# Attention loop of a Perceiver layer: the running maximum over keys is folded by VectorE block transposes and ScalarE partition moves instead of TensorE transposes

## The diff under test

The two groups of four TensorE transposes go, and with them `misc` and `top_col_s`. The fold now runs as follows, with step numbers within the unit:

- Step 14, VectorE, at the head of the step: a transpose of `top` in 32x32 blocks (16 blocks in the free dimension, on each of the four groups of 32 partitions) into `limit`, and a reduction over the 32 innermost elements into `tops[:, 0, :]` [128, 16].
- Step 14, ScalarE, ahead of the score copy: three copies of [32, 16] that bring the groups of partitions 32.., 64.. and 96.. beside the first, on partitions 0 to 31.
- Step 15, VectorE, at the head: a reduction of [32, 16 x 4] to `highest[0:32]`.
- Step 15, ScalarE, ahead of the score copy: three copies of [32, 16] from there to the other groups of partitions.
- Step 16, VectorE, at the head: a block transpose of `highest`, broadcast 32 times, into `limit` [128, 512].
- Line 958 reads `limit` in SBUF in place of `misc` in PSUM, from step 17 on as before.

```diff
-                    if (f := k.unit(KT + 1)):
-                        r, u = f
-                        pe.wait_ge(maxed, (KT - 1) * (unit(r, u) + 1))
-                        wait(pe, shifted, KT * (unit(r, u) - 1))
-                        for q in range(4):
-                            m = pe.transpose(misc[:, u, q, :], top[:, q * P:(q + 1) * P], ident[:, :])
-                        m.then_inc(top_turned, 1)
-                    if (f := k.unit(KT + 3)):
-                        r, u = f
-                        pe.wait_ge(top_col, unit(r, u) + 1)
-                        for q in range(4):
-                            m = pe.transpose(misc[:, u, q, :], top_col_s[:, q:q + 1].broadcast_to([P, P]), ident[:, :])
-                        m.then_inc(top_spread, 1)
...
+                    if (f := k.unit(KT + 1)):
+                        r, u = f
+                        act.wait_ge(top_folded, unit(r, u) + 1)
+                        for n in range(1, 4):
+                            act.activation(tops[0:SQ, n, :], tops[n * SQ:(n + 1) * SQ, 0, :], ACT.Copy).then_inc(top_brought, 1)
+                    if (f := k.unit(KT + 2)):
+                        r, u = f
+                        act.wait_ge(top_col, unit(r, u) + 1)
+                        for n in range(1, 4):
+                            act.activation(highest[n * SQ:(n + 1) * SQ, :], highest[0:SQ, :], ACT.Copy).then_inc(top_shared, 1)
...
+                    if (f := k.unit(KT + 1)):
+                        r, u = f
+                        v.wait_ge(maxed, (KT - 1) * (unit(r, u) + 1))
+                        wait(v, shifted, KT * (unit(r, u) - 1))
+                        v.transpose(limit[:, u], top[:, :]).then_inc(top_turned, 1)
+                        v.wait_ge(top_turned, unit(r, u) + 1)
+                        wait(v, top_col, unit(r, u))
+                        v.tensor_reduce(tops[:, 0, :], limit[:, u].rearrange("p (j i) -> p j i", i=SQ), AX_X, ALU.max
+                                        ).then_inc(top_folded, 1)
                     if (f := k.unit(KT + 2)):
                         r, u = f
-                        v.wait_ge(top_turned, unit(r, u) + 1)
+                        v.wait_ge(top_folded, unit(r, u) + 1)
+                        v.wait_ge(top_brought, 3 * (unit(r, u) + 1))
                         wait(v, top_spread, unit(r, u))
-                        v.tensor_reduce(top_col_s[:, :], misc[:, u], AX_X, ALU.max).then_inc(top_col, 1)
+                        v.tensor_reduce(highest[0:SQ, :], tops[0:SQ, :, :].rearrange("p n j -> p j n"), AX_X, ALU.max
+                                        ).then_inc(top_col, 1)
+                    if (f := k.unit(KT + 3)):
+                        r, u = f
+                        v.wait_ge(top_col, unit(r, u) + 1)
+                        v.wait_ge(top_shared, 3 * (unit(r, u) + 1))
+                        v.wait_ge(top_folded, unit(r, u) + 1)
+                        v.transpose(limit[:, u].rearrange("p (j i) -> p j i", i=SQ),
+                                    highest[:, :].unsqueeze(2).broadcast_to([P, UQ // SQ, SQ])).then_inc(top_spread, 1)
...
-                        v.tensor_tensor(s[0:n, u, t, :], s[0:n, u, t, :], misc[0:n, u], ALU.subtract
+                        v.tensor_tensor(s[0:n, u, t, :], s[0:n, u, t, :], limit[0:n, u], ALU.subtract
                                         ).then_inc(shifted, 1)
```

More of the change, by code:

```diff
@@ L557, in _ @@
                 v.wait_ge(normed, KT)
+SQ = 32
 SLOTS = 2 * KT
@@ L683, in attend @@
         top = sb("top", [P, UQ], F32)
-        top_col_s = sb("top_col_s", [P, 4], F32)
+        tops = sb("tops", [P, 4, UQ // SQ], F32)
+        highest = sb("highest", [P, UQ // SQ], F32)
+        limit = sb("limit", [P, 2, UQ], F32)
         turned, rnow = cx.turned, sb("rnow", [P, KT], F32)
@@ L688, in attend @@
         acc = ps("acc", [P, 2, DC, UQ])
-        misc = ps("misc", [P, 2, 4, P])
         raw_in = [sem(f"raw_in{t}") for t in range(KT)]
@@ L699, in attend @@
         scored, copied, maxed = sem("scored"), sem("copied"), sem("maxed")
-        top_turned, top_col, top_spread = sem("top_turned"), sem("top_col"), sem("top_spread")
+        top_turned, top_folded, top_brought, top_col, top_shared, top_spread = (
+            sem("top_turned"), sem("top_folded"), sem("top_brought"), sem("top_col"), sem("top_shared"), sem("top_spread"))
         shifted, expd, p_high, p_low = sem("shifted"), sem("expd"), sem("p_high"), sem("p_low")
```

## What the kernel has to compute

```
x: (16, 64, 256)   context: (16, 1601, 256)   16 heads of 64
ctx = layernorm(context);  q = layernorm(x) @ Wq;  k, v = split(ctx @ Wkv)
sim  = einsum('bhid,bhjd->bhij', q, k) * 64 ** -0.5
attn = softmax(sim, axis=-1)                  # over the 1601 keys
out  = einsum('bhij,bhjd->bhid', attn, v)
x    = x + out @ Wo
```

## Where the time went without the edit

| | us |
|---|---|
| median of 3 runs | 1774.45 (1774.0 to 1775.4) |
| the profiled execution | 1775.78 |
| its span in the trace | 1774.0 |
| TensorE matmul busy, share of span | 94% |
| VectorE busy, share of span | 83% |
| ScalarE busy, share of span | 70% |

### One profiled run, no edit

One profiled execution on the slowest core, in us unless ns is written; L12 is line 12 of the kernel. 1 busy time (PEld: TensorE's weight loads), 2 busy tenths in 40 slices (PEclk: granted clock), 3 DMA queues, 4 the chain that ended last, 5 costly groups with the idle time before them and its releaser, 6 DMA issues. The chain is left out here.

```text
span 1774.0 us, 32001 instructions
## 1 busy us (share of the span) xinstructions
PE 1672.3 (94%) x9230; PEld 1381.8 (78%) x9230; DVE 1471.5 (83%) x2944; ACT 1238.8 (70%) x2238; POOL 198.9 (11%) x190
## 2 busy tenths in 40 slices
PE   6899999999999999999999999999989549999995
PEld 4678888888888888888888888887556339999995
DVE  6799999899999999899998999888546548888882
ACT  4677877878778787777877877876425336777772
POOL 0000000000000000000000000004002251223222
PEclk9999999999999999999999999999999869999997
DMA  7822231222312222222222223011751067777751
GB/s 280 315 70 80 64 92 56 75 78 65 89 56 82 74 80 77 65 79 73 77 71 80 64 78 108 26 36 60 257 183 71 31 216 223 226 206 229 225 168 21
DMA packets 178722, 199.82 MB, mean 113 GB/s; under 512 B 23504, under 2 KB 138464, under 8 KB 178656
## 3 DMA queue, kind: packets, MB, share of 16 engines
q1 hardware_dynamic: 173568, 192.94, 34.8%
q0 software_dynamic: 5088, 6.07, 2.1%
HBM read 153.98 MB, written 44.99 MB: 112 GB/s over the span
## 5 line engine op out<-in xcount | busy, mean ns | idle before, releaser
L918 ACT ACTIVATE s<-score,rnow 128x512 f32<-128x512 f32 (+1 forms) x416 | 286.8, 689 | 248.5 <-PE score L147 244.3
L145 PE MATMUL score<-qsh,tl 128*128 128x512 f32 (+1 forms) x832 | 331.7, 399 | 7.2 <-DVE tl L995 5.7
L146 PE MATMUL score<-qsl,th 128*128 128x512 f32 (+1 forms) x832 | 326.3, 392 | 0.0
L145 PE MATMUL acc<-ph,cl 128*128 128x512 f32 (+1 forms) x832 | 324.7, 390 | 1.4 <-DVE pl L964 1.4
L147 PE MATMUL score<-qsh,th 128*128 128x512 f32 (+1 forms) x832 | 325.9, 392 | 0.0
L146 PE MATMUL acc<-pl,ch 128*128 128x512 f32 (+1 forms) x832 | 324.3, 390 | 0.0
L147 PE MATMUL acc<-ph,ch 128*128 128x512 f32 (+1 forms) x832 | 324.1, 390 | 0.0
L958 DVE TENSOR_TENSOR s<-s,misc 128x512 f32<-128x512 f32 (+1 forms) x416 | 281.2, 676 | 9.3 <-PE misc L869 8.0
L964 DVE TENSOR_TENSOR pl<-s,ph 128x512 fp32r<-128x512 f32 (+1 forms) x416 | 286.0, 688 | 2.1 <-ACT ph L896 1.9
L896 ACT ACTIVATE ph<-s 128x512 fp32r<-128x512 f32 (+1 forms) x416 | 259.1, 623 | 6.3 <-PE acc L147 6.1
L901 ACT ACTIVATE s<-s 128x512 f32<-128x512 f32 (+1 forms) x416 | 258.5, 621 | 2.4 <-DVE s L958 2.4
(11 more groups left out here) (251 smaller groups left out, 2910.1 us busy)
## 6 DMA issues: line engine op xcount, KB each, us to landing
raw<-in_ctx_in SPq DMA_DIRECT2D x192, 128.0 KB, 2.1
turned<-in_turned_in SPq DMA_DIRECT2D x48, 512.0 KB, 3.7
wr<-in_W SPq DMA_DIRECT2D x45, 512.0 KB, 5.3
queries_scratch<-stage SPq DMA_DIRECT2D x32, 512.0 KB, 3.8
qr<-queries_scratch SPq DMA_DIRECT2D x64, 256.0 KB, 3.5
outputs_scratch<-o SPq DMA_DIRECT2D x64, 256.0 KB, 2.9
at<-outputs_scratch SPq DMA_DIRECT2D x16, 1024.0 KB, 8.1
wr<-in_Wg SPq DMA_DIRECT2D x15, 1024.0 KB, 7.1
```

Source lines behind the costliest of these rows:

```text
L145: pe.matmul(out, wl, mh, start=first, stop=False, **more)
L146: pe.matmul(out, wh, ml, start=False, stop=False, **more)
L918: act.activation(s[0:n, u, t, :], score[0:n, slot(0, u, t) % 2, :], ACT.Copy, scale=rnow[0:n, t:t + 1]).then_inc(copied, 1)
```

## Measured

New time over old: 0.9858, so faster.

| us | before | after |
|---|---|---|
| median of 4 runs | 1774.93 (1774.00 to 1779.11) | 1749.47 (1747.37 to 1754.31) |
| the profiled execution | 1775.78 | 1754.31 |
| its span | 1774.0 | 1752.6 |

The changed kernel takes 0.9858 of the time (95% interval 0.9834 to 0.9882): 25.5 us less. The forecast was 1745.5 in a range of 1741 to 1765. The profiled execution of the changed kernel happens to be its longest, so the traces differ by 21.4 us only. Runs of one kernel spread by some 3 to 5 us either way.

The account below looks back on a forecast made before the run. TensorE was taken to bound the kernel; from the profiled 1775.78 us, 32 x 0.93 saved and 1.0 lost at the ends gave 1747.0, or 1745.5 against the median of 1774.45, in a range of 1741 to 1765.

Parts of the forecast that it names:

- TensorE is the bound and its two groups cost 0.93 us a unit; new floor 35.5.: Attention loop: TensorE waits for nothing; removing its transposes, 0.47 and 0.46 us, takes a unit from 36.43 to 35.5.
- VectorE needs 34.95 us a unit: VectorE in the loop: 33.5 us occupied, less 0.60, plus 0.60, 1.20, 0.11 and 0.14; 0.55 below TensorE's 35.5.
- Rival 1: VectorE becomes the bound at 1.14 us a block transpose, deciding from 0.87: 36.03 us a unit, 1762.5 us; chance 0.13.
- rival 2: VectorE's block transposes take four passes, 2.22 us each: 38.2 us a unit, 1831 us; chance 0.10 together with Rival 3.
- the estimate of 1.24 us and 1769 us: Skill's 311 ns per 128x128 bf16 block transpose, four for 512 columns: VectorE would need 36.2 us a unit.
- Three copies 0.35 us on ScalarE: ScalarE's partition copies, steps 14 and 15: 0.35 us per three, 0.7 a unit, at most 0.6 end to end; not binding.
- Score copy put back: Line 918 on ScalarE, behind the first three copies, is delayed about 0.3 us; TensorE needs that bank two steps later.
- Rival 3: VectorE–ScalarE handovers hold VectorE one 2.72 us step a unit: 1814 us, sign turning at 1.48; chance 0.10 together with rival 2.
- Rival 4: TensorE's matmuls don't close up, the step being held by VectorE or ScalarE at the old pace: 1774 us; chance 0.03.
- Line 958 reads `limit` in SBUF: nothing: VectorE's subtraction reading SBUF instead of PSUM costs nothing more, since line 976 reads two SBUF tiles in the same 0.60.
- The ends of the loop, 1 us: First unit's ScalarE copies and some 1.3 us more of VectorE in the last unit: 1 us lost for both together.
- 1741 to 1750 that it gave TensorE's floor: Time span of the main forecast, TensorE at its floor: ends at nothing or doubled, a group 0.44 to 0.50 us; chance 0.72.

Follow-up runs that it names:

- after_again: The changed kernel itself, nothing altered, run again later beside its variants on one chip: 1754.42 us, 0.9875 of the kernel before.
- psum: Changed kernel with the second block transpose writing the limits to a PSUM bank, from which the subtraction reads: 1751.41 us, 0.9864 of before.
- both: Changed kernel with the limits in PSUM and the first unit's score copy ahead of normalising and the partition copies: 1750.30 us, 0.9859 of before.
- first: Changed kernel with ScalarE's score copy ahead of normalising and the partition copies in steps 14 and 15 of the first unit: 1751.66 us, 0.9862.

## Looking back

### Why the prediction was right, step by step

- *TensorE is the bound and its two groups cost 0.93 us a unit; new floor 35.5.* Right: 35.489, and back to 36.420 with eight idle transposes. (The distance of its matmuls is 1.13 / 5 = 0.226 rather than 0.227 us by the rows shown, and 1747.0 less 1.3 is 1745.7, not 1745.5; nothing hangs on either.)
- *VectorE needs 34.95 us a unit.* Right. While it caught up a delay at the start of the loop, two units of its fold lay 204.84 - 135.09 = 69.75 us apart, 34.9 each. Its parts are off by 0.1 together, all the same way: 0.63 a transpose against 0.60, 0.18 for the small reduction against 0.14, 0.11 for the dependence as taken. In steady state it waits 5.7 us in 500, 0.4 a unit, and at three places, where one was named.
- *Rival 1 (1.14 us a transpose), rival 2 (four passes).* Refuted by the 0.63 us. Their turning points hold: a pace set by VectorE from about 0.55 us more, and a unit at two transposes more (1.47 us) within 0.04 us of the old one, where 1.48 was worked out.
- The Trainium skill's figure (VectorE: DVE Perf Modes, The three transpose paths), from which the estimate of 1.24 us and 1769 us was made, is for bf16 and 128 columns; scaled to 512 columns it comes out at twice the measured 0.63. The Trainium skill's advice to use TensorE for a 128x128 transpose if PSUM will do as destination (same page, Rules for kernel authors) didn't hold here, where TensorE had no time to give and VectorE had 2.95 us a unit.
- *Three copies 0.35 us on ScalarE.* Mis-sized, above the upper bound of 0.6 as well: 0.72. These copies don't overlap (214 ns each, 0.24 from start to start), unlike the neighbours that the overlap was taken from. Off the path in the loop, it cost nothing there.
- *Score copy put back; "Nobody waits for it".* True inside the loop, with a margin: nothing at 0.72 us, 0.8 us in every second unit at 1.44. Not true in the first unit, where TensorE's wait for that copy grew from 1.07 to 2.40 us.
- *Rival 3 (handovers cost a step).* Refuted: the three waits of VectorE are 0.2 to 0.3 us. *Rival 4 (matmuls don't close up).* Refuted by the 35.489 us a unit.
- *Line 958 reads `limit` in SBUF: nothing.* Right in the loop, where GpSimd is busy for 6.3 us in 100; wrong in the last unit, where it cost 3.3 us, and 0.6 between the 30th and 31st copy. The price was taken from a row inside the loop, and the place where GpSimd works beside it wasn't looked at.
- *The ends of the loop, 1 us.* The mis-sized term. By the table it was 3.27 + 4.24 less 1.30 behind the loop = 6.2 us; with 32 x 0.937 = 30.0 us of gain and the 2.39 us of a later start, -30.0 + 6.2 + 2.4 = -21.4. The later start isn't in the medians, 25.5 us apart, as far as they can tell. Of the 7.5 us at the two ends, 3.3 + 0.6 us are the contention with GpSimd, 0.3 the rest of the last unit, 1.25 the copies of the first unit, 0.9 its transposes, which weren't worth what was reckoned, and 1.1 of the first unit is unexplained. The 1.3 us won back lie in the 16 matmuls behind the loop, 4.99 us before at a clock of 0.83 and 3.65 after at 1.00; from the 32nd copy to the self attention's first matmul it is 74.32 and 73.05 us. In the changed kernel the clock had its low stretch in the last unit instead.
- *The time.* 1749.47 lies 4 us above the forecast and inside the 1741 to 1750 that it gave TensorE's floor; the 1754.42 of after_again lies above that and inside the range. Gain a unit, pace and bound came out for the reasons given; the ends did not.

### What to carry to other kernels

Where an engine is busy without a gap, its work can be handed to another at a price of more total work, if the spare time of that one, measured in start distances, covers all of it; here 0.93 us of TensorE were bought with 1.45 us of VectorE and 1.4 us of ScalarE. Leave the last half microsecond alone: the next transpose cost 0.18 of its 0.73 us inside the loop and more at the ends (9 us between the traces), the one after cost all it took. And look at the ends of a loop by themselves, for an operand that moves from PSUM to SBUF too: what is hidden in the steady part is on the path where the other engines start, stop, or begin the next stage.

### What the runs showed of the hardware that had not been expected

- A block transpose of 32x32 blocks over 128 partitions and 512 columns of 4-byte data costs 0.63 us of VectorE, 1.2 ns a column, about as much as a reduction or a subtraction of that size (0.60). It can write to PSUM at the same price (0.71 us, 0.63 from start to start in psum, which kept 35.487 us a unit).
- Partition-moving copies of 32x16 on ScalarE last 214 ns, cost 0.24 us each (three in 0.72) and don't overlap.
- A wait of 2.4 to 2.6 us of TensorE was followed by some microseconds at a clock between 0.66 and 0.83 in some places (109.9 and 1220.9 us after, behind the loop in psum, before and both) and not in others (1237.5 us after, and 1219.6 us in first, where the same wait of 2.51 us stands at the same place as the one of 1220.9). So a gap can cost more than its length, by 1.5 us between first and the changed kernel, and a gain of that size at one gap can be lost at another.
